# A two-block transformer on eight cores: the fold of Wo cut in four entries, and the lists of all engines reordered

### What is the reference?

```python
x = L0_attn_x                                   # (2, 1024, 256), float32
x = x + linear_attention(layernorm(x), w_qkv, w_proj, b_proj)    # relu q and k, 8 heads of 32
x = x + moe(layernorm(x), Wg, W0a, b0a, W0b, b0b, W1a, b1a, W1b, b1b)
x = x + channel_attention(layernorm(x), Wq, bq, Wk, bk, Wv, bv, Wo, bo)
x = x + ffn(layernorm(x), w1, b1, w2, b2)       # w1, w2 ternary, exact gelu

# moe: both experts have 512 hidden units; a token takes one of them
top_expert = argmax(softmax(x @ Wg.T))
out0 = gelu(x @ W0a.T + b0a) @ W0b.T + b0b
out1 = relu(x @ W1a.T + b1a) @ W1b.T + b1b
y = out0 * (top_expert == 0) + out1 * (top_expert != 0)

# channel_attention: 16 heads; attention over 128 channels, from sums over all 1024 tokens
q, k, v = (x @ Wq + bq), (x @ Wk + bk), (x @ Wv + bv)
att = softmax(q @ k / sqrt(128))                # 128 x 128 for each head
y = (att @ v) reordered to (tokens, 16 * 128) @ Wo + bo

# ffn: w -> clip(round(w / mean|w|), -1, 1)
```

### What was edited?

The fold was one entry of GpSimd's list, `wf`: it waited for all four pieces of Wo and then made four additions in a row. Now it is four entries, `wf.0` to `wf.3`, each with its own wait, and other entries stand between them. Besides that, all four lists are put in a new order from the projection on. Nothing is computed that was not computed before. The table of the exponential is loaded by the entry `pre.exp.1` on ScalarE, which now stands behind the softmax entries `s.0` and `s.1`, and `heat.1` has moved from the end of PE's list to a place ahead of `heat.2`.

```diff
--- before.py
+++ after.py
@@ -60,30 +60,30 @@
 
 PE_ORDER = """
 heat.0 wc.wk heat.4 T.0.0 T.0.1 wc.wq K.0 T.0.2 T.0.3 K.1 q.0 ks.0 K.2 q.1 K.3 X.0 X.1 ks.1 ks.2 ks.3 X.2 X.3 q.2 vk
-OT.0 q.3 M OT.1 pr.0 OT.2 pr.1 OT.3 pr.2 T.1.0 pr.3 rk.2 H.0.0 H.0.1 rk.3 H.1.0 T.1.1 H.1.1 Y.0 H.2.0 fs vt.0 H.2.1
-tot vt.1 H.3.0 Y.1 H.3.1 T.1.2 Y.2 H.4.0 H.4.1 ld T.1.3 Y.3 H.5.0 H.5.1 H.6.0 Y.4 H.6.1 ws Y.5 Y.6 G.0 G.1 RW.0 G.2
-G.3 kb.0 kb.1 kb.2 s.0 RW.1 s.1 RW.2 t.0 RW.3 t.1 U.0 U.1 o.0 o.1 heat.2 T.3.0 T.3.1 heat.5 h3.0 h3.1 h3.2 h3.3 y3.0
-y3.1 y3.2 y3.3 heat.1
+OT.0 q.3 M OT.1 pr.0 OT.2 pr.1 OT.3 pr.2 pr.3 T.1.0 rk.2 H.0.0 T.1.1 rk.3 H.0.1 H.1.0 H.1.1 vt.0 tot Y.0 fs H.2.0
+H.2.1 ld H.3.0 vt.1 Y.1 Y.2 T.1.2 T.1.3 H.3.1 H.4.0 H.4.1 Y.3 H.5.0 H.5.1 H.6.0 Y.4 H.6.1 ws Y.5 Y.6 G.0 RW.0 G.1 G.2
+G.3 kb.0 kb.1 kb.2 s.0 s.1 RW.1 RW.2 t.0 RW.3 t.1 U.0 U.1 o.0 o.1 heat.1 heat.2 T.3.0 T.3.1 heat.5 h3.0 h3.1 h3.2
+h3.3 y3.0 y3.1 y3.2 y3.3
 """
 ACT_ORDER = """
 pre.copy.3 W.wk T.0.0 T.0.1 W.wq K.0 T.0.2 T.0.3 W.w0a q.0 K.1 R.0.0 R.0.1 q.1 K.2 K.3 R.0.2 R.0.3 pre.gelu.0 xk
-W.w1a q.2 OT.0 q.3 M OT.1 fa.0 OT.2 fa.1 W.w0b OT.3 N.1.0 T.1.0 W.w1b fa.2 N.1.1 H.0.0 fa.3 H.0.1 W.wo0 T.1.1 H.1.0
-H.1.1 H.2.0 H.2.1 vt.0 ld wd.5.0 vt.1 N.1.2 N.1.3 H.3.0 T.1.2 H.3.1 W.wo2 H.4.0 T.1.3 wd.5.1 H.4.1 H.5.0 W.wo3 H.5.1
-W.k H.6.0 H.6.1 ws N.2.1 R.2.0 R.2.1 N.2.2 R.2.2 N.2.3 R.2.3 evG sx W.wo1 pre.exp.1 s.0 s.1 t.0 t.1 evR U.0 U.1 T.3.0
-T.3.1 pre.gelu.2 h3.0 h3.1 h3.2 h3.3
+W.w1a q.2 W.w0b OT.0 q.3 M fa.0 OT.1 OT.2 fa.1 fa.2 OT.3 N.1.0 W.w1b T.1.0 N.1.1 H.0.0 T.1.1 H.0.1 H.1.0 H.1.1 fa.3
+vt.0 ld wd.5.0 H.2.0 wd.5.1 H.2.1 vt.1 N.1.2 N.1.3 H.3.0 T.1.2 W.wo0 H.3.1 T.1.3 H.4.0 H.4.1 H.5.0 H.5.1 W.wo2 W.k
+H.6.0 H.6.1 R.2.0 N.2.1 ws R.2.1 N.2.2 R.2.2 N.2.3 R.2.3 W.wo3 evG sx W.wo1 s.0 s.1 t.0 evR t.1 U.0 pre.exp.1 U.1
+T.3.0 T.3.1 pre.gelu.2 h3.0 h3.1 h3.2 h3.3
 """
 DVE_ORDER = """
 S.0.0 lW.wk T.0.0 cq T.0.1 lW.wq S.0.1 K.0 N.0.0 T.0.2 N.0.1 T.0.3 S.0.2 K.1 lR.0.0 S.0.3 N.0.2 N.0.3 K.2 K.3 lD.0
-lD.1 nd.0 xk lN.0 nd.1 lD.2 vk nd.2 M lD.3 nd.3 pr.0 S.1.0 gd pr.1 pr.2 S.1.1 mk.2 T.1.0 sl.2 pr.3 lW.w1a.1 mk.3 sl.3
-mk.0 lW.w0b.0 mk.1 lH.0.0 lH.0.1 T.1.1 lH.1.0 mb.0 lH.1.1 fs Y.0 tn S.1.2 S.1.3 lH.2.0 lH.2.1 Y.1 ld T.1.2 lH.3.0
-lH.3.1 mb.1 Y.2 T.1.3 Y.3 lH.4.0 lH.4.1 S.2.0 lH.5.0 lH.5.1 S.2.1 N.2.0 mb.2 lH.6.0 Y.4 mb.3 lH.6.1 Y.5 S.2.2 ft.0
-Y.6 S.2.3 lR.2.2 ft.1 lR.2.3 ft.2 evG ft.3 lsx kb.0 kb.1 kb.2 lW.wo3 s.0 ft.4 s.1 p.0 pb.0 p.1 wb.0 ft.5 evR ft.6
-pb.1 ft.7 wb.1 o.0 S.3.0 o.1 S.3.1 N.3.0 N.3.1 T.3.0 T.3.1 h3.0 h3.1 lg.0 lg.1 h3.2 lg.2 h3.3 lg.3 y3.3
+lD.1 nd.0 xk lN.0 nd.1 lD.2 vk gd M nd.2 lD.3 nd.3 pr.0 S.1.0 pr.1 lW.w1a.1 S.1.1 pr.2 mk.2 pr.3 sl.2 T.1.0 mk.3
+lW.w0b.0 sl.3 mk.0 lH.0.0 T.1.1 lH.0.1 tn mk.1 lH.1.0 lH.1.1 mb.0 fs Y.0 S.1.2 S.1.3 mb.1 lH.2.0 lH.2.1 Y.1 lH.3.0
+T.1.2 lH.3.1 S.2.0 T.1.3 lH.4.0 Y.2 lH.4.1 Y.3 S.2.1 ld lH.5.0 mb.2 lH.5.1 N.2.0 lH.6.0 lH.6.1 Y.4 mb.3 Y.5 S.2.2
+ft.0 Y.6 S.2.3 ft.1 lR.2.2 lR.2.3 ft.2 evG lsx kb.0 kb.1 kb.2 s.0 ft.3 s.1 lW.wo3 p.0 p.1 pb.0 ft.4 ft.5 evR ft.6
+pb.1 wb.0 wb.1 o.0 S.3.0 o.1 S.3.1 N.3.0 N.3.1 T.3.0 T.3.1 ft.7 h3.0 h3.1 lg.0 lg.1 h3.2 h3.3 lg.2 lg.3 y3.3
 """
 POOL_ORDER = """
-S.0.0 S.0.1 B.0.1 S.0.2 lR.0.1 S.0.3 lW.w0a.1 lR.0.2 lR.0.3 B.0.3 bdiff B.0.2 lN.1 lN.2 B.0.0 lW.w0a.0 lN.3 S.1.0
-lW.w0b.1 S.1.1 lW.w1a.0 sc.2 sc.3 B.1.0 lW.w1b.0 lW.w1b.1 gw.2 S.1.2 S.1.3 gw.3 B.1.2 B.1.1 B.1.3 wf S.2.0 lW.k.1
-S.2.1 lW.wo0 lR.2.1 lR.2.0 S.2.2 lW.wo2 S.2.3 lW.k.0 lW.wo1 B.2.0 S.3.0 S.3.1 B.3.0
+S.0.0 S.0.1 B.0.1 S.0.2 lR.0.1 S.0.3 lW.w0a.1 lR.0.2 lR.0.3 bdiff lW.w1a.0 B.0.0 lN.1 B.0.3 lN.2 lN.3 B.0.2 S.1.0
+lW.w0a.0 S.1.1 sc.2 sc.3 lW.w0b.1 lW.w1b.1 B.1.0 B.1.1 lW.w1b.0 gw.2 S.1.2 S.1.3 gw.3 B.1.3 wf.0 B.1.2 wf.1 wf.2
+S.2.0 wf.3 lW.k.1 S.2.1 lW.wo0 lR.2.1 lR.2.0 S.2.2 lW.k.0 S.2.3 B.2.0 lW.wo1 lW.wo2 S.3.0 S.3.1 B.3.0
 """
 
 
@@ -482,18 +482,20 @@
                                              rstd[:, n % 4, i:i + 1], ALU.subtract, ALU.mult)
             last.then_inc(xn_ready, 1)
 
-        def fold_wo(eng):
-
-            for p in range(PAIRS):
-                eng.wait_ge(wo_in[max(p, DENSE - 1)], 16 if p < DENSE else 32)
-            eng.wait_ge(f_abs, 4)
+        def fold_wo(eng, step):
+
             w = raw["wo"]
-            eng.tensor_tensor(fold, w[:, 0:2, :], w[:, 2:4, :], ALU.add).then_inc(folded, 1)
-            for t in range(4, TB, 2):
-                eng.wait_ge(folded, t // 2 - 1)
-                eng.tensor_tensor(fold, fold, w[:, t:t + 2, :], ALU.add).then_inc(folded, 1)
-            eng.wait_ge(folded, TB // 2 - 1)
-            eng.tensor_tensor(fold[:, 0, :], fold[:, 0, :], fold[:, 1, :], ALU.add).then_inc(folded, 1)
+            if step == 0:
+                eng.wait_ge(wo_in[DENSE - 1], 16)
+                eng.wait_ge(f_abs, 4)
+                eng.tensor_tensor(fold, w[:, 0:2, :], w[:, 2:4, :], ALU.add).then_inc(folded, 1)
+                return
+            eng.wait_ge(folded, step)
+            if step < PAIRS - 1:
+                eng.wait_ge(wo_in[step + 1], 32)
+                eng.tensor_tensor(fold, fold, w[:, 2 * step + 2:2 * step + 4, :], ALU.add).then_inc(folded, 1)
+            else:
+                eng.tensor_tensor(fold[:, 0, :], fold[:, 0, :], fold[:, 1, :], ALU.add).then_inc(folded, 1)
 
         def products(eng, p):
 
@@ -584,7 +586,7 @@
                 elif kind == "N":
                     normal_rows(pool, *at)
                 elif kind == "wf":
-                    fold_wo(pool)
+                    fold_wo(pool, *at)
                 elif kind == "lg":
                     low_gelu(pool, *at)
                 elif kind == "lR":
@@ -990,7 +992,7 @@
                                                               ALU.mult, ALU.add)
                     last.then_inc(y_added, 1)
                 elif kind == "wf":
-                    fold_wo(dve)
+                    fold_wo(dve, *at)
                 elif kind == "evG":
                     for c in range(CH):
 
```

### What did one profiled run look like?

How to read it: one execution, slowest core, us unless ns; L and a number is a source line. 1 busy time by engine, 2 the same in 40 slices (tenths; PEclk the granted TensorE clock), 3 DMA queues, 4 the chain that set the end, 5 groups by cost and what they waited for, 6 DMA issues and landing times.

```text
span 139.1 us, 2652 instructions; the slowest of 8 cores (134.6 to 139.1 us)
## 1 busy us (share of the span) xinstructions
PE 128.0 (92%) x877; PEld 117.4 (84%) x877; DVE 102.4 (74%) x259; ACT 81.8 (59%) x174; POOL 73.8 (53%) x85
## 2 busy tenths in 40 slices
PE   6999999999999997899994799999959999996994
PEld 5779999998878996899993799899848888984992
DVE  3049999798879843972599949898568899896382
ACT  4036999477779909968993295924248023503920
POOL 5001377987949794086999727769905500015000
PEclk9999999999999999999999879999999999999999
DMA  4997999800000980892500000000000000000002
GB/s 104 229 302 220 331 352 311 328 2 5 0 2 6 291 313 4 232 375 77 151 2 0 0 5 0 2 0 0 0 5 0 0 0 0 2 5 0 0 0 75
DMA packets 3837, 12.97 MB, mean 93 GB/s; under 512 B 496, under 2 KB 1008, under 8 KB 3184
## 3 DMA queue, kind: packets, MB, share of 16 engines
q1 hardware_dynamic: 3312, 11.22, 25.3%
q0 software_dynamic: 512, 1.58, 3.4%
HBM read 12.01 MB, written 0.79 MB: 92 GB/s over the span
## 4 chain that ended last, share of the span: by engine, by line
PE 58%; POOL 12%; issue 9%; ACT 8%; DMA 7%; DVE 4%; ACTq 0%; POOLq 0%; DVEq 0%
PE ps L1115 35%; PE ps L1106 13%; PE ps L1130 5%; DMA sorted_rows<-xe,slot_of 4%; DMA xe<-sorted_rows 3%; ACT xn L475 3%; PE ps L1153 3%; POOL rstd L617 2%; POOL wo_raw L610 2%; DVE x L971 2%; POOL wo_l L409 2%; POOL xrl L422 2%; PE ps L1198 1%; ACT xrh L689 1%; ACT ps L741 1%
## 5 line engine op out<-in xcount | busy, mean ns | idle before, releaser
L617 POOL TENSOR_TENSOR rstd<-mv,mhalf 128x2 f32<-128x2 f32 (+1 forms) x14 | 10.6, 755 | 29.2 <-DVE mv L849 29.2
L1115 PE MATMUL ps<-second_h,hh 128*128 128x256 f32 (+1 forms) x56 | 14.6, 294 | 0.0
L1115 PE MATMUL ps<-second_l,hh 128*128 128x256 f32 (+1 forms) x56 | 14.0, 283 | 0.0
L740 ACT ACTIVATE hh<-ps,cols 128x256 fp32r<-128x256 f32 x24 | 12.1, 502 | 2.0 <-PE ps L1115 2.0
L645 POOL TENSOR_TENSOR x<-x,rowc 128x512 f32<-128x512 f32 x8 | 10.8, 1348 | 2.6 <-DVE xn L481 2.6
L843 DVE BATCH_NORM_STATS2 stats<-x 128x6 f32<-128x256 f32 x18 | 6.8, 417 | 6.8 <-DMA x<-in_x 6.7
L858 DVE TENSOR_TENSOR xTl<-ps,xTh 128x512 fp32r<-128x512 f32 (+1 forms) x10 | 6.3, 633 | 7.1 <-ACT xTh L681 7.1
L741 ACT ACTIVATE ps<-ps,cols 128x256 f32<-128x256 f32 x24 | 11.6, 482 | 0.0
L1115 PE MATMUL ps<-xTh,first_h 128*128 128x256 f32 x48 | 10.3, 297 | 1.0 <-ACT xTh L681 1.0
L1115 PEld LDWEIGHTS ps<-second_l,hh 128*128 128x128 f32 x56 | 10.7, 192 | 0.2 <-issue 0.2
L1115 PEld LDWEIGHTS ps<-second_h,hh 128*128 128x128 f32 x56 | 10.7, 191 | 0.2 <-issue 0.2
(11 more groups left out here) (239 smaller groups left out, 420.1 us busy)
## 6 DMA issues: line engine op xcount, KB each, us to landing
x<-in_x SPq DMA_DIRECT2D x1, 1024.0 KB, 7.6
rowc<-in_rows SPq DMA_DIRECT2D x1, 1024.0 KB, 15.9
f1raw<-in_f SPq DMA_DIRECT2D x1, 1024.0 KB, 18.1
f2raw<-in_f SPq DMA_DIRECT2D x1, 1024.0 KB, 19.9
wo_raw<-in_wo SPq DMA_DIRECT2D x1, 1024.0 KB, 9.0
xe<-sorted_rows SPq DMA_DIRECT2D x2, 259.0 KB, 5.0
w0a_raw<-in_w0a SPq DMA_DIRECT2D x1, 512.0 KB, 8.9
w0b_raw<-in_w0b SPq DMA_DIRECT2D x1, 512.0 KB, 10.8
```

The costliest lines, as they stand in the source:

```text
L617: nc.gpsimd.tensor_tensor(rstd[:, n % 4, 0:w], mv[:, n % 4, 0:w, 1], mhalf[:, 0:w], ALU.pow).then_inc(rstd_ready, 1)
L740: nc.scalar.activation(hh[u % 2][:, f, :], bank, func, bias=biases_of(u, f, None))
L1115: ins = mm(dst, a, b, start=first and i == 0, stop=last and i == len(terms) - 1)
```

### How long did it take before?

| what | value |
|---|---|
| median of 3 runs | 141.22 us (140.72 to 142.26) |
| the profiled execution | 140.8 us |
| span of its slowest core (4) | 139.1 us |
| spans of the eight cores | 134.6 to 139.1 us |
| mean granted clock of the cores | 0.987 to 1.000 (1.000 on cores 2, 3 and 5; core 4: 0.988) |
| PE busy | 128.0 us, 92% of the span |
| VectorE, ScalarE, GpSimd busy | 74%, 59%, 53% |

### What did the forecast say?

TensorE, busy 92% of the span, was taken to bound the kernel through its waits and clock. Terms of 6.5 us in all would take 141.2 to 134.7; about two thirds kept gave 136.8 us, range 134.6 to 139.4.

### Faster or slower?

Change in run time: -4.0%.

The kernel after takes 136.12 us (median of 6 runs, 135.57 to 138.18), the kernel before beside it 141.82 us (6 runs): a ratio of 0.9597, with a 95% interval of 0.9534 to 0.966. Forecast were 136.8 us, a ratio of 136.8 / 141.22 = 0.969, so the gain is larger than was forecast. Ratios are taken from fast runs alone; the highest run of the kernel after, 138.18 us, counts as slow, with one core at a lower clock (0.987).

A forecast was written before the change was run, and what follows sets the result against it.

The forecast's parts named there:

- The main cause: VectorE's second bias mix, 6.21 us beside GpSimd's fold, delays xTl; moving it early removes TensorE's 2.9 us wait.
- The clock term: After the xTl pause, granted clock 0.72 over 78 to 84 us loses 1.7 us, which should go.
- the discount: On the whole gain: about two thirds kept, as three cores have full clock and some new wait will open.
- the 6.5 us: Whole forecast gain before discount: xTl wait 2.9, clock 1.7, xTh wait 1.0, most of xrh's 0.9 us.
- The rival: Chosen unit's low hidden parts meet the fold, keep wait and clock drop; table load adds 1.3: 142.5 us; slower chance 0.04.
- The strongest way to end slower: Same as the rival: SBUF operands of the chosen unit meet the fold, table load on path, 142.5 us; chance 0.04.
- Two small terms: TensorE's waits on xTh, 1.0 us, and on xrh, most of 0.9 us, should go.
- The 1.0 us wait for a transposed pair's high part (xTh): TensorE's 1.0 us wait should go, as ScalarE turns the second pair ahead of an Abs and a weight copy.
- The 0.9 us wait on the last rows' high part: TensorE's wait on xrh: most of 0.9 us should go, as a wo_l subtraction leaves GpSimd's way.

### Why was the prediction right, and where it was too small?

The kernel became faster, 136.12 us where 136.8 was forecast, in a range of 134.6 to 139.4.

**The main cause was named right.** Before, VectorE added a bias by mask to the second pair of rows (the mix, two instructions with both big operands in SBUF) while GpSimd made the long additions of the fold. The mix took 6.2 us on each of the eight cores instead of 0.9, the low part of a transposed pair came behind it, and TensorE stood 1.8 to 2.9 us. Moving that mix and the bias add it waits for in the kernel before, and nothing else, gave 138.4 us beside 140.88 (a ratio of 0.980), with the mix at 0.88 us and no such wait: half of the gain. Putting these two entries back late in the changed kernel, and nothing else, gave 143.99 us beside 140.88 for the kernel before (ratio 1.022): the mix took 6.35 to 7.73 us and TensorE waited 4.3 to 5.7 us. So between the changed kernel with and without this move lie 6% of the time, more than the whole gain. Part of that excess is the place: with the mix late, the new order of VectorE has statistics of about 1 us between it and the low part.

**That it is GpSimd's work beside it, and not the late release, is shown.** With the fold alone put one entry later in GpSimd's list and the mix where it was, the mix took 1.7 us and the wait behind it was gone. The kernel was slower all the same, 144.52 us, as TensorE then waited 5.4 us for the late fold itself; and three other VectorE operations with operands in SBUF, which the fold now ran beside, took 2.7 to 2.9 us instead of 0.69. Operations that read PSUM kept their times beside the fold (0.68 and 0.87 us in the changed kernel). By the Trainium skill, page "SBUF — State Buffer", section "Who interferes with whom", a VectorE instruction with two SBUF inputs contends with a GpSimd instruction that reads SBUF, and one with at most one SBUF input, outside the 2-port performance modes, does not; the traces agree with both.

**The clock term was right in kind, and reached the slowest cores.** The forecast counted 1.7 us for a granted clock of 0.72 over 6 us. Before, the wait of the slowest core ended at 77.3 us, and its clock was 0.50, which is 1.2 GHz, from 79 to 82 us (window: span, busy PE, PEld, DVE, ACT, POOL, granted clock, DMA):

```profile
79.00:82.00 3.00, 3.00 (x16) 3.00 (x15) 2.36 (x7) 2.88 (x7) 1.02 (x2) 0.50 0.02 5
```

After the change it is 1.00 on all eight cores of the profiled execution. The page "TensorE: Matmul & The Clock Gate" of the Trainium skill, Part 1, "The HAM clock gate", names two levels, 1.2 and 2.4 GHz; the granted clocks of 0.50 and 1.00 agree.

**The step that missed is the discount.** A third of the 6.5 us was taken off because three of eight cores had full clock already and gain no clock term, and because some new wait would open. The spans of those three, though, were 134.6 to 136.1 us, and the four longest, 137.0 to 139.1 us, were all of cores that had lost clock, so the clock term fell on the cores that set the time. From the first transposes to the product with the Gram matrix the three took 91.7 to 92.0 us and the five others 92.4 to 95.4; after the change all eight take 88.4 to 89.9, and the median gained 92.85 - 89.1 = 3.75 us. Core 4, the slowest before, went from 139.1 to 132.0 us, 7.1 us, somewhat more than the sum of 6.5. The slowest span went from 139.1 to 134.4 us, only 4.7 us, because another core is the slowest now: core 7 waited 1.4 us for its input rows (its first transposes start at 9.73 us, those of the others at 8.4 to 9.2), and 0.8 us on the last rows' high part. So something had to be taken off, but not for the reason given first. The wait of 0.8 us stands on that core alone: there the last sorted pair's mix, which comes ahead of the last rows, took 2.24 us beside GpSimd's subtractions, and 0.88 to 1.24 on the others.

**The rival was half there.** The strongest way to end slower was that the operations of the chosen unit, with operands in SBUF, would meet the fold and keep the wait. One of them did meet its last addition, and took 1.86 us instead of 0.69 on core 7, but no wait of TensorE came of it.

**Two small terms were half right.** The 1.0 us wait for a transposed pair's high part (xTh) was to go. Before, it was 1.0 us on cores 4 and 7, 0.5 on core 1 and absent on the other five. It went from there (53.67 us on core 4), and one of 0.7 us stands on all eight cores at an earlier pair (43.31 us on core 4). The 0.9 us wait on the last rows' high part was to go almost wholly: it is gone on seven cores, but still 0.8 on core 7, the slowest. That is not the term's real worth, however. In the kernel before with the second pair's mix early and the last pair's mix one entry later, that wait grew to 2.3 us, the clock fell behind it on seven of eight cores, and the kernel took 140.42 us beside 140.64, the gain of the early mix lost; with GpSimd's subtraction of a piece of Wo also taken from ahead of the last reciprocal root it was 0.9 us, the clock stayed full and the kernel took 137.46 us. The move that the forecast priced below 0.9 us was worth about 3 us there.

**What moved nothing that can be seen.** The fold's cut, which names the change, is worth nothing by itself: with the four additions back in one row behind the bias adds the kernel took 135.33 us beside 140.88 (0.961 against 0.960). With the table load inside the softmax and the last stages in a new order, the time from the product with the Gram matrix to the end is 34.8 us (34.75 before); none of these moves was tried alone. `heat.1` fills a wait of 0.9 us on TensorE near the end, and the step it fills takes as long as before: from VectorE's last addition ahead of it to the last transposes 127.18 - 124.62 = 2.56 us before, 122.52 - 119.96 = 2.56 us after.

**What stays open.** With those two mixes and the subtraction moved in the kernel before, it stood at a ratio of 0.975; the changed one is at 0.960. The medians ahead of the product with the Gram matrix differ by 90.15 - 89.1 = 1.05 us, and the traces show waits there that the changed kernel lacks (0.5 to 1.0 us before the transposes of Wv and, on most cores, 0.3 us on a normalized pair) and others that moved. Behind that product they differ by 35.25 - 34.8 = 0.45 us. Which of the other moves gives it was not tried alone.

### What carries over to other kernels?

Lay the long GpSimd operations beside VectorE operations that read PSUM, and move VectorE operations with two SBUF inputs out of their way: a 0.9 us instruction pair cost 6.2 us here, and half the gain came from moving just it and the bias add it waits for. Price a TensorE wait with the clock that may follow it: a wait of 0.9 us left the clock full in these traces, one of 2.3 us ahead of the product with the Gram matrix halved it on seven of eight cores. And a wait taken away at one point shows up at the next chain that did not get shorter, so follow the next one (here statistics, root, shift, high part) before the first move is called a gain.

### What did the runs show of the hardware that was not expected?

- A waiting VectorE instruction is not always served when GpSimd's running one ends. Before, the mix's first instruction came at 69.51 us, during a GpSimd add that ended at 70.56; the second started only at 73.13, after the next add (70.52 to 72.91) as well. In the changed kernel with the mix put back late, on core 0, it was passed over twice: the first instruction came at 71.08 us, the adds beside it ended at 72.53, 73.68 and 76.01, and it ended at 76.30. With the fold one entry later in GpSimd's list, each of three VectorE operations waited for about one of GpSimd's. What decides this is open.
- It costs GpSimd too: the first addition of the fold took 2.76 us beside those three, against 2.39 to 2.41 us in the other traces.
- The same wait does not halve the clock on every core. Before, waits of 1.8, 2.3 and 2.3 us (cores 3, 2 and 5) left it at 1.00, waits of 2.1, 2.2, 2.4, 2.9 and 2.9 us (cores 7, 0, 1, 4 and 6) did not.
- Clock lost where TensorE has no idle time is dear: with only the two mixes moved, the clock was 0.50 from about 98 to 105 us on six cores, and the stretch from the product with the Gram matrix to the end took 36.85 us instead of 34.7 (medians of the cores), with the same instructions.
